# Dense slots in a routed feed-forward kernel: 16 gathered tiles and 23 pairs of tile and expert, and the first attention placed one turn sooner

## The diff under test

The sorted rows are now packed without gaps: 16 tiles (`TILES`) of 128 rows, all full. A tile may hold rows of several experts, so the loop still takes 23 slots, but a slot is now a pair of tile and expert. Each set has 16 gathers, transposes and copies in place of 23; all 16 transposed tiles of both sequences stay in `xs_t`, and TensorE reads from a second table (`tile_i`) which one a slot multiplies, so it loads two register values for each slot (`load_pair`). The scatters are still 23 for each set; rows of a tile that aren't the slot's expert's go to rows that nobody reads. The routing has more columns in its row-number matmuls (78 for 46), more VectorE operations in `place_c` and `place_e`, and three fewer in `place_a`; the store of zero rows at the start is gone. `BACK` goes from 5 to 4: the first attention stands beside the turns from 28 on, and the read back of a set's rows stands ahead of the weight load of slot 28 in SyncE's queue (it was slot 31).

```diff
--- before.py
+++ after.py
@@ -33,14 +33,14 @@
 E, TOPK, HID = 8, 2, 352
 HC = (HID + P - 1) // P
 HLAST = HID - (HC - 1) * P
-NT = TOPK * SEQ // P + E - 1
+TILES = TOPK * SEQ // P
+NT = TILES + E - 1
 RUN = BATCH * NT
 H, HD = 16, 8
 VW = HD + 1
 LN_EPS, DEN_EPS, THETA = 1e-5, 1e-6, 10000.0
 RING = 8
 LEAD = 6
-XT_RING = 3
 W_RING = 4
 PAIRS = TOPK * TB
 ROWS_ID = PAIRS * P
@@ -70,6 +70,7 @@
         "tiles": np.broadcast_to(np.arange(NT), (P, NT)),
         "lanes": np.broadcast_to(r, (P, P)),
         "row_tile": (r[:, None] * PAIRS) // P - PAIRS,
+        "id_tile": (r[:, None] * PAIRS) // P,
         "row_lane": (r[:, None] * PAIRS) % P + np.arange(PAIRS).reshape(TB, TOPK).T.reshape(-1)[None, :],
         "empty": ROWS_ID + np.arange(NT)[None, :] * P + r[:, None],
     }
@@ -97,7 +98,7 @@
 ALONE = (NORMALISE_2,)
 SECOND = 0
 AHEAD = 1
-BACK = 5
+BACK = 4
 
 
 def plan():
@@ -206,7 +207,7 @@
 
 
     rows_scr, y_scr = ([nc.dram_tensor(f"{n}_scr{b}", [ROWS_ID + tiles * P, D], F32).ap() for b in range(BATCH)]
-                       for n, tiles in (("rows", 1), ("y", NT)))
+                       for n, tiles in (("rows", 0), ("y", NT)))
     rows_tok, y_tok = ([a[0:ROWS_ID].rearrange("(p r) d -> p (r d)", p=P) for a in scr] for scr in (rows_scr, y_scr))
     TW = TOPK * D
     x_tok = x.rearrange("b (t p) d -> b p t d", p=P)
@@ -263,35 +264,41 @@
         tiles_i = sb("tiles_i", [P, E], I32)
         tiles_s = sb("tiles_s", [P, E], I32)
...
         silu = sb("silu", [P, 2, HC * P])
         hid = sb("hid", [P, 2, HC * P])
-        xs_t = sb("xs_t", [P, XT_RING, P])
+        xs_t = sb("xs_t", [P, BATCH * TILES, P])
         y_sb = sb("y_sb", [P, BATCH, NT, D])
 
         by_cos = sb("by_cos", [P, 2, 2 * D])
@@ -317,11 +324,11 @@
         NORM_T = (bank[6], bank[7])
         LOGITS, RANKS = bank[4], bank[5]
         SECOND_LOGITS = YT
-        ROW_IDS = bank[4][:, TB * E:TB * E + 2 * NT]
+        ROW_IDS = bank[4][:, TB * E:TB * E + 2 * TILES + 2 * NT]
 
         PARTS = YT[:, D:D + 2 * H * VW]
 
-        names = """consts_in gate_in bias_in down_w_in attn_w_in zero_w zeroed fixed score_ok lane_ok lanes_ok ids_ok row_ok gate_tr gate_ok
+        names = """consts_in gate_in bias_in down_w_in attn_w_in zero_w fixed score_ok lane_ok lanes_ok ids_ok row_ok spread_ok gate_tr gate_ok
             logits_ok shifted_ok expo_ok picked_ok rank_ok
             expert_ok rows_ok xt_tr xt_ok up_w_pad up1_ok up3_ok silu_ok hid_ok
             y_ok ysb_ok qkv_ok roped_ok v_ok qk_ok q_tr qt_ok kv_ok sums_mm
@@ -355,9 +362,6 @@
                     sp.dma_start(gate_sb[:, :], gate_w).then_inc(S["gate_in"], 16)
                     sp.dma_start(bias[:, :], expert_bias.partition_broadcast(P)).then_inc(S["bias_in"], 16)
 
-            sp.wait_ge(S["zero_w"], 1)
-            for b in range(BATCH):
-                sp.dma_start(rows_scr[b][ROWS_ID:ROWS_ID + P], zeros[:, :]).then_inc(S["zeroed"], 16)
             for c in range(HC):
                 n = P if c < HC - 1 else HLAST
                 sp.dma_start(w2_sb[0:n, :, c, :],
@@ -395,7 +399,7 @@
                 for n in range(n0, n1):
                     load_weights(n)
 
-            at = [(s + 1) * NT + 4 + W_RING for s in range(BATCH)]
+            at = [(s + 1) * NT + BACK - 3 + W_RING for s in range(BATCH)]
             weights(0, at[0])
             load_back(0)
             weights(at[0], RUN)
@@ -430,19 +434,23 @@
                 for n in range(n0, n1):
                     s, j = divmod(n, NT)
                     b = s % BATCH
+                    if j >= TILES:
+                        continue
+                    m = s * TILES + j
                     if j == 0:
-                        g.wait_ge(S["zeroed"], 16 * BATCH)
                         g.wait_ge(S["row_ok"], s + 1)
                         g.wait_ge(rows_out[b], 16 * 2 * (s // BATCH + 1))
-                    if n >= RING:
-                        g.wait_ge(S["xt_tr"], n - RING + 1)
-                    g.indirect_dma_start(xs[:, n % RING, :], None, rows_scr[b],
-                                         bass.IndirectOffsetOnAxis(ap=row_from[:, b, j:j + 1], axis=0)).then_inc(xs_in[n % RING], 16)
+                    if m >= RING:
+                        g.wait_ge(S["xt_tr"], m - RING + 1)
+                    g.indirect_dma_start(xs[:, m % RING, :], None, rows_scr[b],
+                                         bass.IndirectOffsetOnAxis(ap=row_from[:, b, j:j + 1], axis=0)).then_inc(xs_in[m % RING], 16)
 
             def spread_y(n):
 
                 s, j = divmod(n, NT)
                 b = s % BATCH
+                if j == 0:
+                    g.wait_ge(S["spread_ok"], s + 1)
                 g.wait_ge(S["ysb_ok"], n + 1)
                 g.indirect_dma_start(y_scr[b], bass.IndirectOffsetOnAxis(ap=row_i[:, b, j:j + 1], axis=0),
                                      y_sb[:, b, j, :], None).then_inc(y_out[b], 16)
@@ -550,12 +558,12 @@
                 for i in range(PAIRS):
                     if i % HALF == 0:
                         pe.wait_ge(S["lanes_ok"], PAIRS * s + i + HALF)
-                    ins = pe.matmul(ROW_IDS, at_lane[:, i, :], at_tile_id[:, i].rearrange("p w j -> p (w j)"),
+                    ins = pe.matmul(ROW_IDS, at_lane[:, i, :], ids[:, i, :],
                                     start=i == 0, stop=i == PAIRS - 1)
                 ins.then_inc(S["ids_ok"], 1)
 
             used = {"y": 0, "parts": 0}
-            expert = {}
+            expert, tile = {}, {}
 
             def up(r, i):
                 n = r * RUN + i
@@ -567,22 +575,27 @@
                     s, j = divmod(n, NT)
                     if j == 0:
                         pe.wait_ge(S["expert_ok"], s + 1)
-                        load_expert(i, n)
-                    pe.wait_ge(S["xt_ok"], n + 1)
+                        load_pair(i, n)
+                    pe.wait_ge(S["xt_ok"], s * TILES + min(j, TILES - 1) + 1)
                     pe.wait_ge(w_in[n % W_RING], 32 * (n // W_RING + 1))
                     for up_bank, w, done, free in ((UP1, 0, "up1_ok", "silu_ok"), (UP3, 1, "up3_ok", "hid_ok")):
                         wait_from(pe, S[free], n)
                         for c in range(HC):
                             ins = pe.matmul(up_bank[:, c * P:(c + 1) * P], w_up[:, n % W_RING, w, c * P:(c + 1) * P],
-                                            xs_t[:, n % XT_RING, :], start=True, stop=True)
+                                            xs_t[:, bass.ds(tile[i], 1), :], start=True, stop=True)
                         ins.then_inc(S[done], 1)
 
-            def load_expert(i, n):
+            def load_pair(i, n):
                 s, j = divmod(n, NT)
+                tile[i] = pe.value_load(tile_i[0:1, s % BATCH, j:j + 1], min_val=0, max_val=BATCH * TILES - 1)
                 expert[i] = pe.value_load(expert_i[0:1, s % BATCH, j:j + 1], min_val=0, max_val=E - 1)
 
-            def turn_x(m):
-
+            def turn_x(n):
+
+                s, j = divmod(n, NT)
+                if j >= TILES:
+                    return
+                m = s * TILES + j
                 pe.wait_ge(xs_in[m % RING], 16 * (m // RING + 1))
                 wait_from(pe, S["xt_ok"], m)
                 pe.transpose(XT[:, 0:P], xs[:, m % RING, :], ident).then_inc(S["xt_tr"], 1)
@@ -605,7 +618,7 @@
                                         w2_sb[0:k, bass.ds(expert[i - 1], 1), c, :], start=c == 0, stop=c == HC - 1)
                     ins.then_inc(S["y_ok"], 1)
                 if 0 <= i < RUN and (n + 1) % NT != 0:
-                    load_expert(i + 1, n + 1)
+                    load_pair(i + 1, n + 1)
 
             def project(b, c):
                 n = b * TB + c
@@ -768,11 +781,12 @@
 
             def down(r, i):
                 n = r * RUN + i
-                if i + 2 < RUN:
-                    m = n + 2
-                    act.wait_ge(S["xt_tr"], m + 1)
-                    wait_from(act, S["up3_ok"], m - XT_RING + 1)
-                    act.activation(xs_t[:, m % XT_RING, :], XT[:, 0:P], ACT.Copy).then_inc(S["xt_ok"], 1)
+                s, j = divmod(n + 2, NT)
+                if i + 2 < RUN and j < TILES:
+                    act.wait_ge(S["xt_tr"], s * TILES + j + 1)
+                    if j == 0:
+                        wait_from(act, S["up3_ok"], (s - 1) * NT)
+                    act.activation(xs_t[:, s % BATCH * TILES + j, :], XT[:, 0:P], ACT.Copy).then_inc(S["xt_ok"], 1)
                 if 0 <= i - 1:
                     s, j = divmod(n - 1, NT)
                     act.wait_ge(S["y_ok"], n)
@@ -968,12 +982,10 @@
 
                 dve.wait_ge(S["rank_ok"], s + 1)
                 ranks = RANKS[:, 0:(TB + 1) * E].rearrange("p (t e) -> p t e", e=E)
-                link(v.tensor_scalar_add(tiles_i[:, :], ranks[:, TB, :], float(P - 1)))
-                link(v.tensor_scalar(tiles_s[:, :], tiles_i[:, :], P.bit_length() - 1, None, ALU.arith_shift_right))
```

(57 more changed lines are left out.)

## What the kernel has to compute

```python
def ffn(x):                                  # 2048 tokens x 128
    scores = softmax(x @ gate_w.T)           # 8 experts
    _, sel = top_k(scores + expert_bias, 2)
    top_scores = take_along_axis(scores, sel, axis=1).reshape(-1)
    order = argsort(sel.reshape(-1), stable=True)
    token_idx = order // 2
    routed = x[token_idx] * top_scores[order][:, None]
    # expert e owns the rows starts[e]:ends[e] of the sorted list
    #   h = silu(xe @ w1[e]) * (xe @ w3[e]);  out += h @ w2[e] * mask_e
    routed_out = grouped_ffn(routed, w1, w2, w3, counts)
    return zeros_like(x).at[token_idx].add(routed_out)

def attn(x):                                 # 16 heads of 8, linear attention
    q, k, v = heads(x @ wq), heads(x @ wk), heads(x @ wv)
    Q, K = relu(rope(q)), relu(rope(k))
    kv_cumsum = cumsum(einsum('blhd,blhm->blhdm', K, v), axis=1)
    k_cumsum = cumsum(K, axis=1)
    out = einsum('blhd,blhdm->blhm', Q, kv_cumsum) / (einsum('blhd,blhd->blh', Q, k_cumsum)[..., None] + 1e-6)
    return out.reshape(x.shape) @ wo

x = x + 0.5 * ffn(layernorm(x))
x = x + attn(layernorm(x))
x = x + 0.5 * ffn(layernorm(x))
```

## The kernel as it stood

| what | value |
|---|---|
| median of 3 runs | 390.1 us (389.94 to 390.4) |
| the profiled execution, its own time | 391.23 us |
| its span in the trace | 389.4 us |
| TensorE busy (matmul) | 317.6 us, 82% |
| VectorE, ScalarE, GpSimd busy | 219.5, 147.7, 241.0 us |
| granted TensorE clock, mean of the span | 0.945 of full speed |
| gathers and scatters by GpSimd | 92 and 92 |

### Profiler output for the unedited kernel

The page is one execution under the profiler, slowest core; times in us unless marked ns, Lnnn a source line. Parts: engine busy times, 40 slices in busy tenths (PEclk is TensorE's granted clock), DMA queues, the critical chain, the costliest instruction groups (busy, mean ns, idle before and its releaser), DMA issues.

```text
span 389.4 us, 8183 instructions
## 1 busy us (share of the span) xinstructions
PE 317.6 (82%) x2281; PEld 283.6 (73%) x2281; DVE 219.5 (56%) x808; ACT 147.7 (38%) x435; POOL 241.0 (62%) x237
## 2 busy tenths in 40 slices
PE   2546999999787999998854799998896899898770
PEld 2445989998676888877743687887785799798760
DVE  6771783222192898975684658888749522521213
ACT  2462565443323323223651333232256354343320
POOL 3216677777786777782228386868664477777730
PEclk9999999999968999999975889999999999999985
DMA  7627787776661322223038423232335586976605
GB/s 211 132 108 207 209 257 249 208 218 187 194 228 60 101 69 85 76 85 90 20 130 287 134 67 89 64 90 66 103 108 168 185 238 189 314 209 189 192 33 162
DMA packets 44201, 58.52 MB, mean 150 GB/s; under 512 B 6776, under 2 KB 38016, under 8 KB 44160
## 3 DMA queue, kind: packets, MB, share of 16 engines
q1 hardware_dynamic: 36832, 41.22, 36.2%
q0 software_dynamic: 5888, 12.07, 9.9%
q10 hardware_dynamic: 1440, 4.72, 3.3%
HBM read 46.58 MB, written 11.40 MB: 149 GB/s over the span
## 4 chain that ended last, share of the span: by engine, by line
PE 39%; POOL 20%; DVE 15%; DMA 13%; issue 7%; ACT 4%; SPq 1%; ACTq 0%; POOLq 0%; DVEq 0%
PE bank L576 14%; PE bank L604 9%; POOL xs L439 7%; POOL kv L470 7%; PE bank L636 6%; DMA xs<-rows_scr,row_from 6%; POOL y_scr L447 6%; DMA y_scr<-y_sb,row_i 2%; DMA back<-y_scr 2%; PE bank L588 2%; DVE at_lane L1006 2%; PE bank L521 2%; PE bank L532 2%; DVE hid L1032 2%; DMA consts_sb<-consts 1%
## 5 line engine op out<-in xcount | busy, mean ns | idle before, releaser
L576 PE MATMUL bank<-xs_t,w_up 128*128 128x128 f32 x1104 | 150.6, 288 | 9.5 <-DVE hid L1032 5.5
L576 PEld LDWEIGHTS bank<-xs_t,w_up 128*128 128x128 f32 x1104 | 140.1, 202 | 17.5 <-DVE hid L1032 6.6
L447 POOL DMA_INDIRECT y_scr<-y_sb,row_i x92 | 91.3, 993 | 53.3 <-ACT y_sb L779 34.7
L439 POOL DMA_INDIRECT xs<-rows_scr,row_from x92 | 89.8, 976 | 48.0 <-issue 22.4
L1032 DVE TENSOR_TENSOR hid<-silu,bank 128x384 f32<-128x384 f32 x92 | 50.7, 551 | 93.4 <-PE bank L576 88.6
L604 PE MATMUL bank<-w_sb,hid 128*128 x552 | 82.1, 287 | 3.9 <-DVE own L1107 1.8
L604 PEld LDWEIGHTS bank<-w_sb,hid 128*128 128x128 f32 x552 | 72.0, 199 | 7.4 <-issue 5.8
L767 ACT ACTIVATE silu<-bank 128x384 f32<-128x384 f32 x92 | 45.1, 490 | 59.9 <-PE bank L576 56.8
L775 ACT ACTIVATE xs_t<-bank 128x128 f32<-128x128 f32 x92 | 25.3, 276 | 48.9 <-PE bank L588 48.8
L636 PE MATMUL bank<-kv,consts_sb 128*128 128x288 f32 x128 | 38.0, 420 | 3.9 <-POOL kv L470 3.6
L779 ACT ACTIVATE y_sb<-bank 128x128 f32<-128x128 f32 x92 | 25.5, 277 | 41.1 <-PE bank L604 39.8
(11 more groups left out here) (103 smaller groups left out, 295.6 us busy)
## 6 DMA issues: line engine op xcount, KB each, us to landing
w_up<-in_L_ffn_w_dram SPq DMA_DIRECT2D x184, 176.0 KB
rows_scr<-rows ACTq DMA_DIRECT2D x8, 512.0 KB, 3.9
back<-y_scr SPq DMA_DIRECT2D x14, 256.0 KB, 4.0
xs<-rows_scr,row_from POOLq DMA_INDIRECT x92
y_scr<-y_sb,row_i POOLq DMA_INDIRECT x92
x_sb<-in_L_attn_x_dram SPq DMA_DIRECT2D x4, 256.0 KB, 4.3
w_sb<-in_L_ffn_w_dram SPq DMA_DIRECT2D x2, 512.0 KB, 7.0
out_dram<-x_sb SPq DMA_DIRECT2D x8, 128.0 KB, 2.5
```

The source lines that it names most:

```text
L439: g.indirect_dma_start(xs[:, n % RING, :], None, rows_scr[b], bass.IndirectOffsetOnAxis(ap=row_from[:, b, j:j + 1], axis=0)).then_inc(xs_i ...
L447: g.indirect_dma_start(y_scr[b], bass.IndirectOffsetOnAxis(ap=row_i[:, b, j:j + 1], axis=0), y_sb[:, b, j, :], None).then_inc(y_out[b], 16)
L576: ins = pe.matmul(up_bank[:, c * P:(c + 1) * P], w_up[:, n % W_RING, w, c * P:(c + 1) * P], xs_t[:, n % XT_RING, :], start=True, stop=True)
```

## Forecast, written ahead of the run

GpSimd's gathers and scatters pace turns between routings and beside no attention (2.56 us; TensorE needs 2.12); beside attention TensorE is busy. Terms -4.5 + 2 - 4.5 - 1 + 2 + 1.5 = -4.5, plus lags caught up: 385.0 us, range 377.5 to 391.0.

## On the chip

The kernel now needs 5.7% more time.

| | median | to the kernel before |
|---|---|---|
| kernel before, in the same runs | 390.02 us | 1 |
| changed kernel | 411.27 us | 1.0567 (95% interval 1.0503 to 1.0631) |
| span in the trace, before and after | 389.4 and 410.1 us | |

The account below looks back on a forecast made before the run.

Parts of the forecast that it names:

- the term for the second register load: TensorE's queue, each slot: the load may show where the queue has run dry; 1 to 2 us added in all.
- strongest way to slower: Load not hidden, 0.1 us or more on each of 92 turns, weight stall full 7 us: 394 us; slower 0.16.
- The gain of the dense slots: Fewer gathers: 4 to 5 us in the first set, about 9 in the last, perhaps 1 beside the attentions.
- The two terms of the loop: First set's 7 turns fall from 2.56 to 2.12 us, 4 to 5 us sooner; last set gains about 9 us.
- The routings: About three more VectorE operations each, less three dropped: 0.5 to 1 us, three times on the path, 2 us.
- The placement: Attention one turn sooner gives back about 2 us; slot 28's weights behind the read back stall some 5 us.

## Review

### Why the prediction was wrong

**Main cause.** TensorE's queue was asked to load a second number into a register for each of the 92 slots, and this isn't hidden behind the matmuls. It lengthens a turn that TensorE paces from 2.12 to 2.35 us, and with what it costs beside the attentions it is the larger part of the 21 us lost. Three pairs of kernels show it: with the second load and its use taken out of the changed kernel, the time fell from 411.3 to 392.4 us; with the read back and the first attention at their old places, taking them out made 403.2 into 381.9 us; and one useless load of this kind added to the kernel before made 388.4 into 401.8 us (3.3%), with turns of 2.34 us.

92 turns of 0.23 us would also give 21 us, but that agreement is luck, as the load costs a different amount in each stretch. By the traces of the pair that differ in the load alone, 403.2 and 381.9 us, it costs 3.6 us up to the read back of the first set, 8.2 from there to the second run, 5.2 from there to the read back of the third set, and 2.4 from there to the last scatter. Beside the attention it costs more for each turn than elsewhere: three chunks of the second attention, one turn each, took 6.42 us apiece in the kernel before and 6.82 in the changed one, 0.40 us for each turn. Part of it is seen right behind the loads, as idle time ahead of matmuls of the attention:

```profile
261.87 1.23 PE L649 MATMUL bank<-kv,consts_sb 128*128 128x288 f32 x4 [0.42 <-issue]
```

The useless load costs only 13 us in the kernel before, since in parts of the first and the last set GpSimd already takes 2.56 us a turn and the load hides behind that: up to the read back of the first set it costs nothing (102.17 us for 102.95), nor from the read back of the third set on (49.6 us for 50.0). The changed kernel removed that cover too.

**The step that failed** is the term for the second register load. The prediction took it at 1 to 2 us in all, and read it from a single place where TensorE's queue had run dry: 0.26 us of "issue" behind a wait. It measured 18 to 19 us in the changed kernel and 21 to 22 without the early placement. In the steady turns of the kernel before nothing of the first load could be seen (1.34 + 0.11 + 0.67 us of matmuls fill 2.12 us exactly), and the prediction did not ask how much of a second one would fit. The sequencer's records show it: a load with its two small instructions keeps the sequencer for 0.65 us, and it was done only 0.41 us before the next turn's weight loads were due. By an estimate from these two numbers a second one is 0.24 us too long, and 0.23 us was measured. In the changed kernel the row of the up matmuls' weight loads has 31.5 us of idle time that ends by "issue", against 5.8 us before. With the placement undone it is 20.5 us, and with the second load gone as well 5.7, so 15 us of it go with the load and 11 with the placement. The prediction had named this very course as its strongest way to slower, 0.1 us or more for each turn and a time of 394 us; the direction was that way's, and the size was over twice as large, 0.23 us for each turn and up to 0.31 us in the turns without a transpose (2.32 against 2.01 us).

The Trainium skill, in "Perfetto Trace Analysis", section "Sequencer Loop", says that the sequencer of an engine pushes engine instructions into a queue, while control instructions are executed by the sequencer itself. The trace agrees: the loads stand in the sequencer's own records with 0.30 us each, a weight load of the up matmuls takes 202 ns in both kernels, and the time shows as gaps of 0.2 to 0.3 us ahead of the first group behind the loads.

The load is not the whole miss. With it taken out and the placement left in, the kernel still took 392.4 us, 1.1% more than the kernel before and above the forecast range. The rest lies in the two terms that follow.

**The gain of the dense slots** was forecast at 4.5 us in the first set, about 9 in the last and 1 beside the attentions, less 2 for the longer routings: 12.5 us once the register load and the placement are set aside. With neither of those costs the dense kernel measured 381.9 us, 6.2 us below the kernel before (3.8 to 10.3 by the interval, 7.8 by the spans of the traces). The two terms of the loop were nearly right: the read back of the first set was issued 3.8 us sooner, and in the last set the turns from slot 28 on took 38.2 us for 46.2. The mechanism was right there too, since GpSimd's pace of 2.56 us gave way to TensorE's 2.12. But the forecast had GpSimd set the pace of the last set from 307 us on, and in the trace of the kernel before the up matmuls start 2.12 us apart until 327.54 us, so those nine turns had nothing to give.

**The routings** are where that forecast was mis-sized. They were put at 0.5 to 1 us each by the added VectorE operations. In the first routing the longer chain cost nothing in all: the first up matmuls began at 34.62 us in the dense kernel without the two costs and at 34.48 in the kernel before. Around the fourth, the one of the last set, over 3 us went: the row numbers were ready 2.9 us ahead of the kernel before, and slot 28's up matmuls began 0.4 us behind it. Of this 1.4 us are the longer list, behind which `hid` waits 2.4 us where it waited 1.0. TensorE also ran at the lower clock there, 2.43 us for a group of 1.50; the clock had fallen ahead of that list, behind a wait of 1.67 us for VectorE, and other executions of this kernel had a higher mean clock. The prediction priced the operations, and neither TensorE's wait for them nor the clock behind a pause.

**The placement** was put at 2 us for one more turn behind the routing and some 5 us for the weights of slot 28 behind the read back. By itself it cost 5 to 6.5 us (1.4 to 8.9) in the kernel before, and with it undone the changed kernel went from 411.3 to 403.2 us, 7 to 8 us. In the dense kernel without the second load, which is the one that the prediction had in mind, it cost 10.5 to 11.5 us (392.4 us for 381.9), more than forecast. The place of the read back in SyncE's queue doesn't make this cost alone: with it put back and the attention left one turn early, the median was 409.1 us. In the first set a wait of 4.0 us for weights became one of 4.3 us for VectorE, which stood at the early `combine`; in the last set, where there is no attention, the wait of 4.45 us for weights went away. The data read back are there no sooner, so whatever stands behind a wait for them in a queue that keeps its order waits too.

**What stays open** is whether a load placed earlier in the turn, or one load for several slots, would hide. Neither was tried. Of the 0.65 us that a load keeps the sequencer, its record covers 0.30 and those of the two small instructions 0.15 and 0.02; what the rest is no record shows. Whether the address instruction ahead of the up matmuls adds anything wasn't measured by itself; the useless load, which has none, makes the same pace. Why a turn beside the attention loses 0.40 us and not 0.23 wasn't traced either.

### What to carry to other kernels

A run of matmuls without gaps doesn't show how much room the engine's queue has left for control work; here the sequencer's records did, 0.41 us of it. Before a change adds a register load or an address for each turn, take one slot's worth of it, add it uselessly to the kernel at hand and time it; here one such run would have said 13 us. And when one pacer is removed (GpSimd's 2.56 us a turn), price the next one with everything that the change gives it, not as it stood before: it was to gain 0.44 us a turn and lost half of that to its own new work. An earlier place in the order helps only where the data is there earlier; here SyncE's queue paid 4.0 us at the early place and, with that undone, VectorE's paid 4.3.

### What the runs showed of the hardware that was not expected

A register load on TensorE's queue, with its two small instructions, costs about 0.23 us of a 2.12 us turn when it is the second one, and nothing visible when it is the first, though each keeps the sequencer for 0.65 us. With the useless load added to the kernel before, turns of 2.19 and 2.39 us alternate rather than each taking 2.34; what makes the alternation was not looked into. A pause of 4.45 us on TensorE is followed by a group of up matmuls at 2.93 us for 1.60, the lower of the two clock levels (1.2 GHz for 2.4), so a wait of this length costs over a microsecond more than it lasts.
